# Attention: four PSUM banks for the first pass, the turned maxima in the values' bank, one bank for the adapter products

### What is the reference?

```python
scores = jnp.einsum('bnth,bnsh->bnts', q, k) * (1.0 / math.sqrt(h))
scores = jnp.where(causal, scores, -jnp.inf)
attn = jax.nn.softmax(scores, axis=-1)
out = jnp.einsum('bnts,bnsh->bnth', attn, v)
out = out.transpose(0, 2, 1, 3).reshape(B, T, C)
s = jnp.einsum('btc,dc->btd', out, wo)
...
h = jnp.einsum('nd,krd->nkr', xf, A)
out = jnp.einsum('nkr,kdr->nd', h * G[:, :, None], B)
g = _silu(out * SCALING)
x = x + s * g
```

### What was edited?

`p1` gets four banks, so that `maxima` waits for the reduction two slots back and not for the last one. The turned maxima go into `po`, between one unit's values and the next one's, with waits in both directions. `ph` is one bank: each dealt product waits until the one before has been read. `turn_maxima` comes after the dealt steps of slot 2, `copy_values` moves from step 6 to step 4 and `keep_rows` from step 5 to step 6 of ScalarE's unit. The first two units' dealt steps start one slot later, and the first multiplication by gates moves ahead of the second unit's reductions.

```diff
@@ -1936,11 +1936,10 @@
         wb = [t[:].rearrange("p k t -> p (k t)").rearrange("p (n c) -> p n c", c=L) for t in xT]
         wo = [second(f"wo{i}", [P, KD, DM], V1_at + i * KD * DM * 4) for i in range(2)]
         s_last, xr, ga, pr, res = (PT[:, i:j] for i, j in ((0, 4), (4, 8), (8, 10), (10, 12), (12, 14)))
-        p1 = ctx.enter_context(nc.psum_tensor("fi_p1", [P, 2, 512], F32))
+        p1 = ctx.enter_context(nc.psum_tensor("fi_p1", [P, 4, 512], F32))
         p2 = ctx.enter_context(nc.psum_tensor("fi_p2", [P, 2, 512], F32))
         po = ctx.enter_context(nc.psum_tensor("fi_po", [P, 512], F32))
-        px = ctx.enter_context(nc.psum_tensor("fi_px", [P, 512], F32))
-        ph = ctx.enter_context(nc.psum_tensor("fi_ph", [P, 2, 512], F32))
+        ph = ctx.enter_context(nc.psum_tensor("fi_ph", [P, 512], F32))
         neg_d, rows_d = sem("neg_d"), [sem("rows_d0"), sem("rows_d1")]
         spread = [sem("spread0"), sem("spread1")]
         ldq = [sem(f"ldq{i}") for i in range(SB)]
@@ -2008,8 +2007,8 @@
         h_low = lambda b, k: hs_low1[2 * k // KT][:, k % (KT // 2), :] if b else hs_low[:, k, :]
         hs = lambda b, k, t: (hs_high[:, KT * b + k, tile(t)], h_low(b, k)[:, tile(t)])
         s_of = lambda i: s_acc[:, i, :] if i < TH else s_last[:, i - TH, :]
-        out_bank = {i: (p1[:, i % 2, :], ph[:, i % 2, :])[i // 2 % 2] for i in range(TH, TT)}
-        up_bank = [px[:], p2[:, 0, :], p2[:, 1, :], po[:]]
+        out_bank = {i: p1[:, i - TH, :] for i in range(TH, TT)}
+        up_bank = [ph[:], p2[:, 0, :], p2[:, 1, :], po[:]]
 
         @block.sync
         def _(sp):
@@ -2135,24 +2134,28 @@
                 q, n = w % SB, BK * w + 2 * slot
                 if slot == 0 and w >= 3:
                     pe.wait_ge(ldq[q], 16 * 4 * ((w - 3) // SB + 1))
-                pe.wait_ge(mx_d, n)
+                if n >= 2:
+                    pe.wait_ge(mx_d, n - 2)
                 at = 0
                 for e in range(len(bank(2 * slot))):
                     for o in range(2):
                         h, j = bank(2 * slot + o)[e]
                         i, c = TH - 1 - j, L - j * P
-                        pe.matmul(p1[:, o, at:at + c], QK[half(o, KB), q, 0, h // 2, tile(i)], QK[half(o, KB), q, 1, h // 2, 0:c],
+                        pe.matmul(p1[:, n % 4 + o, at:at + c], QK[half(o, KB), q, 0, h // 2, tile(i)], QK[half(o, KB), q, 1, h // 2, 0:c],
                                   start=(e == 0), stop=False)
                     at += c
 
-            def mask_maxima(slot):
-                masked([diagonal(p1[:, o, :], slot, False) for o in range(2)], 0, s1)
+            def mask_maxima(w, slot):
+                masked([diagonal(p1[:, (BK * w + 2 * slot) % 4 + o, :], slot, False) for o in range(2)], 0, s1)
 
             def turn_maxima(w):
                 pe.wait_ge(part_d, 4 * (w + 1))
-                pe.wait_ge(np_d, w)
+                if w >= 2:
+                    pe.wait_ge(oT_d, w - 1)
+                elif w:
+                    pe.wait_ge(np_d, 1)
                 for i in range(TH):
-                    last = pe.matmul(px[0:3 * HU, tile(i)], parts[:, w % 2, i].rearrange("p o a g -> p (o a g)"), identb[:],
+                    last = pe.matmul(po[0:3 * HU, tile(i)], parts[:, w % 2, i].rearrange("p o a g -> p (o a g)"), identb[:],
                                      start=True, stop=True)
                 last.then_inc(mt, 1)
 
@@ -2178,6 +2181,7 @@
 
                 if j == 0:
                     pe.wait_ge(ex_d, BK * (v + 1))
+                    pe.wait_ge(np_d, min(v + 2, NU))
                     pe.wait_ge(oT_d, v)
                 for c in range(HU):
                     s, at = place[c, j]
@@ -2189,8 +2193,8 @@
 
             def use_free(n):
 
-                if n >= 2:
-                    kind, i = uses[n - 2]
+                if n:
+                    kind, i = uses[n - 1]
                     pe.wait_ge(hg_d if kind == "d" else f_d, i + 1)
 
             def down(n, k):
@@ -2201,7 +2205,7 @@
                     use_free(at)
                     if i >= 2:
                         pe.wait_ge(wl_d, piece_no["a", i] + 1)
-                last = matmul3(pe, ph[:, at % 2, :], both(wa, slice(None), i % 2, tile(k)),
+                last = matmul3(pe, ph[:], both(wa, slice(None), i % 2, tile(k)),
                                both(xT, slice(None), k, slice(b * L, (b + 1) * L)), k == 0, k == KD - 1)
                 if k == KD - 1:
                     last.then_inc(hp, 1)
@@ -2210,7 +2214,7 @@
 
                 if i < TH:
                     at = uses.index(("o", i))
-                    dst = ph[:, at % 2, :]
+                    dst = ph[:]
                     if k == 0:
                         use_free(at)
                         pe.wait_ge(ol_d, KD)
@@ -2223,8 +2227,6 @@
                         pe.wait_ge(ol_d, KD + k + 1)
                     if k == 0:
                         pe.wait_ge(mx_d, BK * NU)
-                        pe.wait_ge(hg_d, N)
-                        pe.wait_ge(f_d, TH)
                 last = matmul3(pe, dst, both(ons, slice(None), k, tile(i % TH)), both(wo, slice(None), k), k == 0, k == KD - 1)
                 if k == KD - 1:
                     last.then_inc(fo, 1)
@@ -2233,7 +2235,8 @@
 
                 b = i // TH
                 if i == 0:
-                    pe.wait_ge(np_d, NU)
+                    pe.wait_ge(hg_d, N)
+                    pe.wait_ge(f_d, TH)
                 elif i < 3:
                     pe.wait_ge(ex_d, BK * NU)
                 elif i == 3:
@@ -2251,11 +2254,11 @@
             for w in range(2):
                 for s in range(BK // 2):
                     maxima(w, s)
-                    mask_maxima(s)
+                    mask_maxima(w, s)
                     if w == 1 and s == 3:
                         turn_maxima(0)
-                    if s < KD:
-                        down(w, s)
+                    if s:
+                        down(w, s - 1)
             for o in range(2):
                 pe.wait_ge(rows_d[o], 16 * SB)
             for v in range(NU):
@@ -2267,15 +2270,15 @@
                         maxima(v + 2, s)
                     scores(v, s)
                     if v + 2 < NU:
-                        mask_maxima(s)
+                        mask_maxima(v + 2, s)
                     mask_scores(s)
-                    if s == 2 and v + 1 < NU:
-                        turn_maxima(v + 1)
                     if v:
                         for j in ((0,), (1, 2, 3), (), (), ())[s]:
                             values(v - 1, j)
                     for f, u, k in steps[2 * s * len(steps) // BK:2 * (s + 1) * len(steps) // BK]:
                         down(u, k) if f == "d" else output(u, k)
+                    if s == 2 and v + 1 < NU:
+                        turn_maxima(v + 1)
             for j in range(TH):
                 values(NU - 1, j)
             up(0)
@@ -2294,7 +2297,7 @@
                 act.wait_ge(mt, w + 1)
                 if w:
                     act.wait_ge(ldm[(w - 1) % SB], 32 * ((w - 1) // SB + 1))
-                act.activation(nparts[:], px[0:3 * HU, :], ACT.Copy).then_inc(np_d, 1)
+                act.activation(nparts[:], po[0:3 * HU, :], ACT.Copy).then_inc(np_d, 1)
 
             def weigh(v, s):
                 n = BK * v + s
@@ -2336,7 +2339,7 @@
                 act.wait_ge(fo, i + 1)
                 if i >= TH:
                     act.wait_ge(pv, NU)
-                act.activation(s_of(i), ph[:, uses.index(("o", i)) % 2, :] if i < TH else out_bank[i], ACT.Copy).then_inc(f_d, 1)
+                act.activation(s_of(i), ph[:] if i < TH else out_bank[i], ACT.Copy).then_inc(f_d, 1)
 
             def gate(i):
                 act.wait_ge(fp, i + 1)
@@ -2354,10 +2357,10 @@
                         high(KD)
                     if s == 2 and v == OUT0 + 3:
                         high(KD + 1)
-                    if s == 5 and v + 1 < NU:
+                    if s == 4 and v:
+                        copy_values(v - 1)
+                    if s == 6 and v + 1 < NU:
                         keep_rows(v + 1)
-                    if s == 6 and v:
-                        copy_values(v - 1)
                     if s == 8 and v in split_in:
                         for n in split_in[v]:
                             split_high(n)
@@ -2459,7 +2462,7 @@
                 dve.wait_ge(s1, n + 1)
                 if s == 0 and w >= 2:
                     dve.wait_ge(part_d, 4 * (w - 1))
-                src = p1[:, n % 2, :]
+                src = p1[:, n % 4, :]
                 o, kind = s % 2, s // 2
                 if kind == 4:
                     dst, src = mx[:, w % 2, 1, o, :], src.rearrange("p (a c) -> p a c", c=2 * P)
@@ -2479,7 +2482,7 @@
 
                 dve.wait_ge(ldg[n % 2], 16 * (n // 2 + 1))
                 dve.wait_ge(hp, n + 1)
```

(7 more changed lines are left out.)

### What does the profiler show before the change?

The page is one execution under the profiler, slowest core; times in us unless marked ns, Lnnn a source line. Parts: engine busy times, 40 slices in busy tenths (PEclk is TensorE's granted clock), DMA queues, the critical chain, the costliest instruction groups (busy, mean ns, idle before and its releaser), DMA issues. The chain is left out here.

```text
span 1547.6 us, 25173 instructions
## 1 busy us (share of the span) xinstructions
PE 1425.4 (92%) x8344; PEld 1070.8 (69%) x8344; DVE 1145.4 (74%) x1567; ACT 611.9 (40%) x1078; POOL 739.4 (48%) x661
## 2 busy tenths in 40 slices
PE   4799999999999999999999979999479989989998
PEld 3578877887788788778877858777356645445557
DVE  5797898888988978988889856455677655666652
ACT  4344443433433444334434312454233214445551
POOL 3166667666766666676666452221656100222240
PEclk8899999999999999999999989999779979999999
DMA  5233232233323422333332226696735644555232
GB/s 186 83 123 104 89 116 90 96 122 115 102 86 104 128 96 89 114 93 97 116 116 75 80 89 212 213 407 228 223 130 204 167 125 133 148 149 145 78 89 82
DMA packets 89412, 202.79 MB, mean 131 GB/s; under 512 B 13704, under 2 KB 15368, under 8 KB 88952
## 3 DMA queue, kind: packets, MB, share of 16 engines
q1 hardware_dynamic: 85576, 189.50, 38.1%
q0 software_dynamic: 3760, 12.32, 2.6%
HBM read 169.29 MB, written 36.19 MB: 133 GB/s over the span
## 5 line engine op out<-in xcount | busy, mean ns | idle before, releaser
L929 DVE SCALAR_TENSOR_TENSOR ss_cv<-ss_pp,ss_cpar,ss_cv 128x511 f32<-128x511 f32 (+2 forms) x288 | 214.4, 746 | 26.9 <-ACT ss_cv L779 19.5
L949 DVE TENSOR_TENSOR_SCAN ss_Lm<-ss_daz,ss_id 128x1024 f32<-128x1024 f32 x64 | 198.4, 3100 | 0.4
L72 PE MATMUL ss_pp<-xT,wx 128*128 128x512 f32 x384 | 159.2, 415 | 13.7 <-PEq L61 8.9
L73 PE MATMUL ss_pp<-xT,wx 128*128 128x512 f32 x384 | 150.9, 393 | 0.0
L74 PE MATMUL ss_pp<-xT,wx 128*128 128x512 f32 x384 | 150.6, 392 | 0.0
L2304 ACT ACTIVATE fi_PT<-fi_p 128x512 f32<-128x512 f32 x160 | 89.9, 595 | 113.8 <-PE fi_p L2122 113.8
L1097 POOL TENSOR_TENSOR ss_CD<-ss_din,ss_Cc 128x1024 f32<-128x1024 f32 x48 | 119.9, 2498 | 20.5 <-ACT ss_Cc L799 20.5
L1124 POOL TENSOR_TENSOR ss_rstd<-ss_var,ss_half 128x1 f32<-128x1 f32 x64 | 67.4, 1053 | 116.7 <-DVE ss_var L1008 116.2
L1111 POOL TENSOR_TENSOR ss_z<-ss_zf,ss_z 128x512 fp32r<-128x512 f32 x64 | 102.4, 1600 | 28.8 <-ACT ss_z L845 28.7
L72 PE MATMUL ss_pt<-ss_wo,ss_z 128*128 128x512 f32 x256 | 108.0, 422 | 2.3 <-POOL ss_z L1111 2.3
L779 ACT ACTIVATE ss_cv<-ss_pp,ss_cpar 128x512 f32<-128x512 f32 x96 | 74.0, 771 | 86.2 <-PE ss_pp L74 86.2
(11 more groups left out here) (369 smaller groups left out, 3572.7 us busy)
## 6 DMA issues: line engine op xcount, KB each, us to landing
ss_daz<-daz_dram SPq DMA_DIRECT2D x64, 512.0 KB, 3.8
ss_stage<-w_pieces SPq DMA_DIRECT2D x102, 256.0 KB
ss_din<-din_dram SPq DMA_DIRECT2D x48, 512.0 KB, 5.3
mo_raw_gu<-w_gu SPq DMA_DIRECT2D x34, 512.0 KB, 5.5
mo_raw_dn<-w_dn SPq DMA_DIRECT2D x35, 256.0 KB, 6.9
y_dram<-x SPq DMA_DIRECT2D x31, 256.0 KB, 6.0
QK<-q_stack SPq DMA_DIRECT2D x32, 192.0 KB, 4.5
QK<-k_stack SPq DMA_DIRECT2D x32, 192.0 KB, 5.7
```

The source lines that it names most:

```text
L72: pe.matmul(out, lhs[0], rhs[0], start=start, stop=False)
L73: pe.matmul(out, lhs[0], rhs[1], start=False, stop=False)
L929: dve.scalar_tensor_tensor(cv[:, m % 2, i:], pp[:, m % 2, :L - i], cpar[:, m, KC - 1 - i:KC - i], cv[:, m % 2, i:], ALU.mult, ALU.add).the ...
L949: dve.tensor_tensor_scan(Lm[:, j % 2, :], daz[:, j % 2, :], id8[:].rearrange("p h t -> p (h t)"), 0.0, ALU.mult, ALU.add).then_inc(scan, 1)
```

### What were the times without the change?

| what | value |
|---|---|
| median of three runs | 1551.77 us |
| profiled execution, its own time | 1549.42 us |
| its span | 1547.6 us |
| TensorE (PE) busy over the span | 1425.4 us, 92% |
| VectorE (DVE) busy | 1145.4 us, 74% |
| ScalarE (ACT) busy | 611.9 us, 40% |
| granted TensorE clock, mean | 0.967 |
| PE busy, 1260 to 1280 us | 17.89 of 20 us, clock 0.74 |
| PE busy, 1300 to 1340 us | 35.80 of 40 us, clock 1.00 |
| PE busy, 1340 to 1380 us | 35.77 of 40 us, clock 1.00 |
| PE busy, 1420 to 1460 us | 39.58 of 40 us, clock 1.00 |

### Did it help?

Slower: a run takes 0.51% more time than it did.

The changed kernel takes 1558.57 us (median of six runs, 1556.31 to 1560.68) against 1552.4 us for the kernel before (six runs). The ratio is 1.0051, 95% interval 1.0035 to 1.0066: slower by 6.2 us in the medians and by about 8 us, 5.4 to 10.2 us, by the ratio. The forecast was 1549.5 us, no change, with a range up to 1558 us.

The account below looks back on a forecast made before the run. The prediction saw TensorE busy about 36 of every 40 us in attention, its gaps mostly waits for first-pass banks to be read. Sum: 1551.8 - 7 + 5 = about 1549.8 us; predicted 1549.5 us, range 1541 to 1558.

Parts of the forecast that it names:

- the waits for the reductions would go (19.7 us): Attention phase, 1240 to 1500 us: four banks remove nearly all 19.7 us of TensorE's waits for VectorE to read first-pass banks.
- 1.1 us a unit of these waits would come off the end: Slots 0, 1 and 4 shrink some 1.1 us a unit; 0.6 us kept for 11 units, about 7 us gained.
- the forecast's "few tenths": Next unit's scores may wait a few tenths of a us for rows, as the row copy comes 2 us later.
- the copies on ScalarE would hold slots 2 and 3 near 2.5 us: Row copy in slot 3, copy of the values in slot 2: both slots stay near 2.5 us.
- The forecast's way to the slower side: Later row copy: transfer 1.5 us after the scores want it in each of 13 units, time about 1558 us.
- the two units with dealt outputs would lose 5 us: One adapter bank: output 0 waits near 1.4 us, the next about 1.3 us more; 5 us lost over two units.
- the opening would neither gain nor lose: Opening two units: first product multiplied before the second starts, gate rows land late, which eats the gain there.
- "slower": Whole kernel: slower than before by over 0.3%, chance 0.25.

### Why was the prediction wrong?

**The outcome in one statement.** The kernel is slower, 1558.57 us against 1552.4 us, because dealt adapter products and outputs now wait for one PSUM bank, and the gain that was to pay for it did not come. Cut into stages, the ten steady units are equal (139.35 us before and 139.11 us after, where the forecast had 6 us less), and 7.0 us are lost in the two units that hold dealt outputs (35.01 us before, 42.05 us after). The single bank put alone into the kernel before made it slower by 0.40% (0.19 to 0.61%). The loss can be bought back in more than one place. With the waits at the dealt outputs taken out by order alone, the changed kernel took 1552.18 us, equal to before; with the wait for gate rows in the opening taken out too, 1547.60 us. With neither, but with ScalarE's copy of the turned maxima one step earlier, it took 1549.87 us, against 1550.72 us for the kernel before on the same chip.

**That the waits for the reductions would go (19.7 us): right.** None of weight is left in the changed kernel's list of waits.

**That 1.1 us a unit of these waits would come off the end, in slots 0, 1 and 4, and 0.6 us of it, 7 us in 11 units, would remain: the step that failed.** Ten units gave 0.24 us in all. This is the time from one slot's scores to the next slot's, in us, as the mean of the ten steady units (the last two columns are the changed kernel with ScalarE's copy of the turned maxima one step earlier, and the kernel before with the turned maxima moved alone):

| behind slot | before | after | after, copy earlier | maxima moved alone |
|---|---|---|---|---|
| 0 | 2.52 | 2.15 | 2.15 | 2.51 |
| 1 | 3.59 | 3.59 | 3.62 | 3.59 |
| 2 | 2.48 | 2.65 | 2.66 | 3.17 |
| 3 | 2.55 | 2.51 | 2.08 | 2.61 |
| 4 | 2.79 | 3.00 | 2.87 | 2.84 |

Slot 0 alone shrank, by 0.37 us. Slot 1 had nothing to give: none of the waits for a reduction lay there in any of the ten units before. Slot 4 grew by 0.21 us, because TensorE now waits there for the transferred rows (seven waits, 3.9 us in ten units) and once, for 2.22 us instead of 0.55 us, for an exponential. Without the waits for rows slot 4 would have shrunk by about 0.2 us (an estimate: 3.00 - 0.39 against 2.79). So the mis-sized term is the 1.1 us a unit: the trace gives about 0.55 us. Two costs of about the same sum stand against it: the rows took about 0.39 us, which is the forecast's "few tenths", and slot 2 grew by 0.17 us, where the turn waits 0.47 us in each unit for the copy of the values.

**That the copies on ScalarE would hold slots 2 and 3 near 2.5 us: right** (2.65 and 2.51 us), and for slot 3 this was the dear part. (In the kernel before, the copy of the values was said to end 0.5 us before the exponential; it ends at 1354.87, that much before the exponential's end at 1355.36, and after its start at 1354.75.) The copy of the turned maxima sits between two exponentials that the scores of slot 4 wait for, and its transfer lands after the next unit's scores want it. In the timeline of the changed kernel:

```profile
1353.27 0.59 ACT L2313 ACTIVATE fi_oT<-fi_po 128x512 f32<-128x512 f32 x1
...
1356.14 0.57 ACT L2300 ACTIVATE fi_nparts<-fi_po 12x512 f32<-12x512 f32 x1
...
1356.73 1.56 SPq L2049 DMA_DIRECT2D QK<-fi_nparts  x2
...
1357.23 0.50 PE L2173 MATMUL fi_p<-QK 51*128 51x256 f32 x4 [0.39 <-ACT fi_PT L2307]
...
1360.45 0.50 PE L2173 MATMUL fi_p<-QK 51*128 51x512 f32 x2 [1.05 <-DMA QK<-fi_nparts]
```

The copy starts at 1356.14, 2.9 us behind that of the values, the transfers leave at 1356.73, and the scores of the next unit wait 1.05 us for them. With this copy alone put back one step earlier, the ten units took 133.77 us, 5.3 us less, and 4.3 us of that came off slot 3, the slot that the forecast had taken as fixed. With the move of the turned maxima alone, on two first-pass banks, the ten units took 147.24 us, 7.9 us more than before, 6.9 us of it in slot 2. There the turn waits for the copy of the values, and three late reductions on VectorE hold TensorE for 1.22 to 2.07 us; on four banks TensorE waits for no reduction there.

The forecast's way to the slower side was a late transfer that costs 1.5 us in each of 13 units and gives about 1558 us. The measured 1558.57 us lies beside that number by luck: in the ten units the late rows cost 3.9 us and cancelled a gain, and the units got no longer.

**That the two units with dealt outputs would lose 5 us: right in the waits, low in the whole.** The waits were 1.21 and 1.30 us in each, 5.0 us; the forecast had 1.4 and 1.3 us (the trace of the kernel before gives 1.5 us for the first: the output starts at 1423.72, the product is read out by 1424.55 + 0.68). The units grew by 7.0 us. About 1.5 us of the rest is the clock: over the first 3.2 us of unit 11 the granted clock was 0.53 of full speed, near the 1.2 GHz level, and the first product matmul in it took 0.80 us instead of 0.50. With the output waits gone unit 11 still took 19.03 us, unit 12 17.44 us. TensorE had stood still for 2.22 us just before, for an exponential behind the late transfer of an output weight. What makes the clock fall stays open: over the same 3.2 us it was 0.54 behind a wait of 1.48 us (with the output waits gone), and 1.00 behind one of 2.17 us (with the copy of the turned maxima one step earlier). The Trainium skill (TensorE: Matmul & The Clock Gate, What's actually happening) says that the throttled state is the default and activity releases it. This trace agrees in that the clock came back under load, 1.00 from 3.2 us into the unit.

**That the opening would neither gain nor lose: right** (39.03 and 38.47 us). TensorE waits 7.31 us there for the first gate product, which waits 7.22 us for its gate rows, and the waits for reductions that the four banks took out of the opening were 6.8 us. Rows loaded first shorten the opening to 35.48 us and the kernel to 1553.49 us. The forecast took this for even and did not see 5 us to be had.

**The time and the range.** The range ended at 1558 us, 0.6 us short; "slower" had a chance of 0.25. Terms of gain and loss that are each several us and all rest on one order of copies deserved a wider range.

What stays open, besides the clock: four first-pass banks never ran without the moved maxima, since with them and a bank of their own for the turned maxima none of the eight would be left for the adapter products. So what they would give alone is not measured.

### What carries over to other kernels?

All eight PSUM banks were in use, so a bank given to one stage is taken from another: price the stage that gives it at its densest stretch, where TensorE has no idle time (the two units that were 17.5 us of work in 17.5 us), and not on the average. (The Trainium skill, PSUM — Partial Sum Buffer, Specifications (TRN2), has eight banks a partition, and the kernel before allocates eight.) Price the stage that receives it slot by slot: a list of waits over the phase does not say in which interval they lie, and an interval that held none (slot 1, 3.59 us before and after) gives nothing back. When a copy feeds a transfer that the next round needs, one step in an engine's order is dear: one step earlier was worth 5.3 us in ten units here. Look from the copy to its last reader before moving it. And a product in a lone bank should be read out before the next piece of unrelated work on the reading engine: one line of order on VectorE, one on ScalarE and the cut of TensorE's steps brought back 5.6 us in two units.

### What did the runs show of the hardware that was not expected?

A wait of 7.31 us in the opening cost far less than itself: without it the opening was 3.0 us shorter (38.47 and 35.48 us). The changed kernel's opening was at the low clock from 1256 to 1270 us (granted 0.58), the kernel before had its own stretch from 1258 to 1271 us at 0.62 without such a wait, and both openings have a mean clock of 0.78. With the wait gone the mean was still 0.76. So the low clock there does not need that wait; only with the single bank and two first-pass banks, in the longest opening of all (44.75 us), was the mean lower, 0.66.

Nor does the length of a wait tell the clock behind it. At one place, ahead of unit 11, TensorE stood still for 2.22, 2.00, 1.93, 1.48 and 2.17 us in five versions of the changed kernel. The granted clock over the first 3.2 us of unit 11 was 0.53, 0.52, 0.54, 0.54 and 1.00.
